# Two cross attentions: operand rows placed by DMA, and the score banks regrouped

### Which function is being tuned?

```python
# first cross attention: t, s run over 256 columns, kc = 8
q = _rope(proj(Wq, bq, x)); k = _rope(proj(Wk, bk, ctx)); v = proj(Wv, bv, ctx)
scores = einsum('bhqd,bhkd->bhqk', q, k) / sqrt(8)
out = einsum('bhqk,bhkd->bhqd', softmax(scores), v)
x = x + proj(Wo, bo, out)

# second cross attention: q, k, v all from x; ctx only gates the result
band = abs(idx[:, None] - idx[None, :]) <= 64
scores = where(band, einsum('bqhd,bkhd->bhqk', q, k) / sqrt(8), finfo.min)
o = softmax(scores) @ v @ w_out.T + b_out
x = x + (relu(o) * ctx) @ w_ct + b_ct
```

### What does the change do?

The operand tiles `qk` now hold four steps and two pairs. Selection matrices, the matmuls with them and the two ScalarE copies that followed are gone: SyncE issues 24 DMAs for each pair that write `hi` and `lo` rows of queries and keys to every fourth row of `qk`. The softmax denominators are no longer spread and inverted in each step. VectorE copies a step's raw output to SBUF; once for each pair four DMAs gather the denominators, ScalarE takes their logarithm and exponential, four DMAs spread the reciprocals, and GpSimd multiplies. The score banks become two double banks with one maximum reduction for each (two heads), and the transposed scores use one double bank in place of two. Projections use the small bank, one step apart; the keys' projection is done two pairs ahead. The bands are added ahead of the waits for operands.

```diff
-        ps_scores = [ps(f"ps_scores{v}", [P, 512]) for v in two]
-        ps_sT = [ps(f"ps_sT{v}", [P, 2, 2 * E]) for v in two]
+        ps_scores = [ps(f"ps_scores{v}", [P, 2, 512]) for v in two]
+        ps_sT = ps("ps_sT", [P, 2, 512])
         ps_small = ps("ps_small", [P, 512])
         ps_out = ps("ps_out", [P, 512])
...
+            def move_operands(c, at, which):
+                pair, v = c.body * 2 + at, at % 2
+                waits_apart(sp, core.passed, (lo_ready, 2 * pair + (2 if which == 0 else 1)))
+                if not (is_first(c) and at < 2):
+                    waits_apart(sp, core.passed, (sT_filled, 8 * pair - 8))
+                for u in range(UNITS):
+                    for part, source in enumerate((hi, lo, hi) if which == 0 else (hi, hi, lo)):
+                        sp.dma_start(every_fourth_row(qk[v][:, u, which, :].bitcast(F32), part),
+                                     source[v][ROW * u:ROW * u + ROW, which, :].bitcast(F32))\
+                          .then_inc(ops_loaded[v], 16)
...
+            def gather_denominators(c, at):
+                pair, v = c.body * 2 + at, at % 2
+                waits_apart(sp, core.passed, (out_freed, c.number(OUT, "O", 4 * at + 3) + 2))
+                waits_apart(sp, core.passed, (ln_ready, pair))
+                for u in range(UNITS):
+                    sp.dma_start(den[ROW * u:ROW * u + ROW, :], every_fourth_row(raw[v][:, u, :], 1))\
+                      .then_inc(den_loaded, 16)
+            def spread_reciprocals(c, at):
+                pair = c.body * 2 + at
+                waits_apart(sp, core.passed, (rec_ready, pair + 1))
+                waits_apart(sp, core.passed, (on_ready, pair))
+                for u in range(UNITS):
+                    sp.dma_start(every_fourth_row(rec_rows[:, u, :], 0), rec[ROW * u:ROW * u + ROW, :])\
+                      .then_inc(rec_loaded, 16)
+            def body(c):
+                for at in two:
+                    if not (is_last(c) and at == 1):
+                        move_operands(c, at + 1, 1)
+                    if not second and not is_last(c):
+                        waits_apart(sp, core.passed, (small_freed, c.number(SMALL, "V", at) + 1))
+                        next_context(c, at + 2)
+                    if not (is_first(c) and at == 0):
+                        gather_denominators(c, at - 1)
+                    if not (is_last(c) and at == 1):
+                        move_operands(c, at + 1, 0)
+                    if not (is_first(c) and at == 0):
+                        spread_reciprocals(c, at - 1)
+                    if second and not (is_first(c) and at == 0) and not (is_last(c) and at == 1):
+                        waits_apart(sp, core.passed, (gated_ready, c.body * 2 + at))
+                        next_context(c, at + 1)
+            move_operands(Clock(orders, 0), 0, 1)
+            move_operands(Clock(orders, 0), 0, 0)
...
-            def operands(c, j):
-                u, v = j % UNITS, (j // UNITS) % 2
-                fill(SMALL, c.number(SMALL, "QK", j))
-                pe.wait_ge(lo_ready, 2 * (c.body * 2 + j // UNITS) + 2)
-                pe.wait_ge(hi_ready, 2 * (c.body * 2 + j // UNITS) + 2)
-                for which in two:
-                    pe.matmul(ps_small[:, which * E:(which + 1) * E], sel[:, u, 2 * which, :], hi[v][:, which, :],
-                              start=True, stop=False)
-                    mm = pe.matmul(ps_small[:, which * E:(which + 1) * E], sel[:, u, 2 * which + 1, :],
-                                   lo[v][:, which, :], start=False, stop=True)
...
             def queries_and_maxima(c, j):
                 u, v = j % UNITS, (j // UNITS) % 2
-                pe.wait_ge(scores_freed, c.number(SCORES, "S", j, 3) + 1)
+                pe.wait_ge(scores_freed, c.number(SCORES, "S", j, 1) + 1)
                 fill(SMALL, c.number(SMALL, "QM", j))
-                pe.matmul(ps_small[:, 0:E], sel[:, u, 0, :], hi[v][:, 0, :], start=True, stop=False)
+                pe.matmul(ps_small[:, 0:E], ident_r[:, :], qk[v][:, u, 0, :], start=True, stop=False,
+                          skip_group_check=True)
                 for half in two:
-                    pe.matmul(ps_small[:, half * P:(half + 1) * P], mx[j % 2][:, half, :], ident_r[:, :],
-                              start=False, stop=False, skip_group_check=True)
-                pe.matmul(ps_small[:, 0:E], sel[:, u, 1, :], lo[v][:, 0, :], start=False, stop=True)\
-                  .then_inc(small_filled, 1)
+                    mm = pe.matmul(ps_small[:, half * P:(half + 1) * P], mx[j % 2][:, half, :], ident_r[:, :],
+                                   start=False, stop=True, skip_group_check=True)
+                mm.then_inc(small_filled, 1)
...
+            def scores(c, j, duo):
...
+                if u == 0 and duo == 0:
+                    pe.wait_ge(ops_loaded[v], 2 * OPERAND_LOADS * (c.body + at // 2 + 1))
                 for half in two:
...
-                        mm = pe.matmul(ps_scores[m][:, half * KW:(half + 1) * KW],
-                                       qk[j % 2][r, 0, half * P:(half + 1) * P],
-                                       qk[j % 2][r, 1, base(half):base(half) + KW], start=not second, stop=True,
+                        mm = pe.matmul(ps_scores[duo][:, m, half * KW:(half + 1) * KW],
+                                       qk[v][r, u, 0, half * P:(half + 1) * P],
+                                       qk[v][r, u, 1, base(half):base(half) + KW], start=not second, stop=True,
...
+            def scores_T_bands(c, j, duo):
+                wait(pe, exp_ready, 2 * c.step(j) + duo)
...
-                    if u == project_at(second) and not (is_last(c) and at == 1):
-                        project(c, at + 1, (at + 1) % 2)
-                    if u == 1 and not (is_last(c) and at == 1):
-                        project_v(c, at + 1, (at + 1) % 2)
-                    if u == 1 and not (is_first(c) and at == 0):
-                        output(c, at - 1)
-                    if second and u == 2 and not (is_first(c) and at == 0):
-                        gate_output(c, at - 1)
+                    queries_and_maxima(c, j)
                     if more:
-                        operands(c, j + 1)
+                        scores_bands(c, j + 1, 0)
+                    scores_T_bands(c, j, 0)
+                    if more:
+                        scores(c, j + 1, 0)
+                    scores_T(c, j, 0)
                     if not (is_first(c) and j == 0):
                         values(c, j - 1)
-                    queries_and_maxima(c, j)
+                    if u == 3 and not is_last(c):
+                        project(c, "Pk", at + 2)
+                    if u == 0 and not (is_last(c) and at == 1):
+                        project(c, "Pq", at + 1)
+                    if u == 1 and not (is_last(c) and at == 1):
+                        project_v(c, at + 1)
                     if more:
-                        pe.wait_ge(small_freed, c.number(SMALL, "QK", j + 1) + 1)
-                        scores(c, j + 1, 0)
-                    pe.wait_ge(small_freed, c.number(SMALL, "QM", j) + 1)
-                    scores_T(c, j, 0)
-                    scores_T(c, j, 1)
+                        scores_bands(c, j + 1, 1)
+                    scores_T_bands(c, j, 1)
                     if more:
                         scores(c, j + 1, 1)
+                    scores_T(c, j, 1)
+                    if u == 3 and not (is_first(c) and at == 0):
...
-            def keep_operands(c, j):
-                act.wait_ge(small_filled, c.number(SMALL, "QK", j) + 1)
-                act.activation(qk[j % 2][:, 0, :], ps_small[:, 0:E], ACT.Copy)
-                act.activation(qk[j % 2][:, 1, :], ps_small[:, E:2 * E], ACT.Identity, bias=onerow[:, 0:1])\
-                   .then_inc(small_freed, 1)
...
+            def reciprocals(c, at):
+                pair = c.body * 2 + at
+                act.wait_ge(den_loaded, 64 * pair + 64)
                 act.activation(lnden[:, :], den[:, :], ACT.Ln).then_inc(ln_ready, 1)
-                act.wait_ge(ln_ready, c.step(j) + 1)
+                wait(act, rec_loaded, 64 * pair)
+                act.wait_ge(ln_ready, pair + 1)
                 act.activation(rec[:, :], lnden[:, :], ACT.Exp, scale=-1.0).then_inc(rec_ready, 1)
...
+                    keep_queries(c, j)
+                    exps(c, j, 0)
                     if u == 1 and not (is_last(c) and at == 1):
-                        keep_v(c, at + 1, (at + 1) % 2)
-                    if second and u == 1 and not (is_first(c) and at == 0):
+                        keep_v(c, at + 1)
+                    if u == 1 and not (is_first(c) and at == 0):
+                        reciprocals(c, at - 1)
+                    exps(c, j, 1)
+                    if second and u == 3 and not (is_first(c) and at == 0):
                         relu(c, at - 1)
```

(184 more changed lines are left out.)

186 lines of the change are left out of this document (84 added, 102 removed).

### What does the profiler show before the change?

One profiled execution on the slowest core, in us unless ns is written; L12 is line 12 of the kernel. 1 busy time (PEld: TensorE's weight loads), 2 busy tenths in 40 slices (PEclk: granted clock), 3 DMA queues, 4 the chain that ended last, 5 costly groups with the idle time before them and its releaser, 6 DMA issues. The chain is left out here.

```text
span 4672.1 us, 80334 instructions
## 1 busy us (share of the span) xinstructions
PE 4007.8 (86%) x27413; PEld 2778.2 (59%) x27414; DVE 2293.5 (49%) x4683; ACT 2020.3 (43%) x4150; POOL 874.3 (19%) x1173
## 2 busy tenths in 40 slices
PE   5887788888879296999999999999699999998765
PEld 3655455555559264566666666666566666667765
DVE  7886466666643744434444444344254455543312
ACT  3443455555541010555555555555255555553111
POOL 1222111111100043322222222222011111110023
PEclk8787688788879555999999999999699999999877
DMA  1000000000000133200000000000000000001034
GB/s 46 0 0 9 14 6 4 4 4 6 4 18 29 56 97 100 74 0 0 0 0 0 0 0 0 0 0 1 16 6 4 6 4 4 4 6 63 29 118 135
DMA packets 84738, 101.55 MB, mean 22 GB/s; under 512 B 12066, under 2 KB 73134, under 8 KB 84640
## 3 DMA queue, kind: packets, MB, share of 16 engines
q1 hardware_dynamic: 75920, 80.44, 5.6%
q0 software_dynamic: 8720, 19.81, 1.6%
HBM read 69.14 MB, written 27.00 MB: 21 GB/s over the span
## 5 line engine op out<-in xcount | busy, mean ns | idle before, releaser
L1916 PE MATMUL d_ps_chunk<-d_w_qkv,d_xT 128*128 128x512 f32 x1536 | 714.2, 599 | 0.6 <-ACT d_xT L1999 0.6
L2118 DVE TENSOR_REDUCE d_ss<-d_sq 128x4 f32<-128x512 f32 x256 | 175.3, 685 | 766.6 <-ACT d_sq L2020 766.6
L1916 PEld LDWEIGHTS d_ps_chunk<-d_w_qkv,d_xT 128*128 128x128 f32 x1536 | 275.9, 191 | 258.1 <-issue 251.4
L1110 DVE TENSOR_REDUCE e_mx<-e_ps_scores 128x2 fp32r<-128x384 f32 x512 | 262.0, 554 | 295.7 <-PE e_ps_scores L865 295.6
L1110 DVE TENSOR_REDUCE b_mx<-b_ps_scores 128x2 fp32r<-128x512 f32 x512 | 330.1, 687 | 114.7 <-PE b_ps_scores L865 114.6
L2016 ACT ACTIVATE d_raw<-d_ps_chunk 128x512 f32<-128x512 f32 x256 | 152.9, 597 | 426.3 <-PE d_ps_chunk L1916 425.8
L1956 PEld LDWEIGHTS d_ps_heads<-d_pn,d_vv 64*128 64x128 f32 x2048 | 244.8, 194 | 98.5 <-issue 73.3
L1956 PE MATMUL d_ps_heads<-d_pn,d_vv 64*128 64x64 f32 x2048 | 262.3, 282 | 5.5 <-DVE d_pn L2139 4.2
L2082 POOL TENSOR_TENSOR d_rr<-d_ms,d_power 128x4 f32<-128x4 f32 x256 | 258.1, 1008 | 21.3
L981 ACT ACTIVATE b_pT<-b_ps_sT 128x1024 f32<-128x1024 f32 x256 | 248.0, 1021 | 4.6 <-PE b_ps_sT L881 4.0
L981 ACT ACTIVATE e_pT<-e_ps_sT 128x768 f32<-128x768 f32 x256 | 207.8, 812 | 88.5 <-PE e_ps_sT L881 72.1
(11 more groups left out here) (314 smaller groups left out, 8140.1 us busy)
## 6 DMA issues: line engine op xcount, KB each, us to landing
e_w_gu<-in_moe_w_gu SPq DMA_DIRECT2D x32, 352.0 KB
moe_rows<-s_rows SPq DMA_DIRECT2D x64, 128.0 KB, 2.0
d_w_qkv<-in_L1a_w_qkv SPq DMA_DIRECT2D x12, 512.0 KB, 9.4
e_w_gu<-in_moe_w_gu SPq DMA_DIRECT2D x8, 768.0 KB
e_w_down<-in_moe_w_down SPq DMA_DIRECT2D x32, 176.0 KB
x_rows<-in_x SPq DMA_DIRECT2D x8, 512.0 KB, 7.3
b_ctx<-in_ctx SPq DMA_DIRECT2D x32, 128.0 KB, 2.0
moe_x<-x_rows SPq DMA_DIRECT2D x1, 4096.0 KB, 13.6
```

Of the source, the lines that this page charges most:

```text
L1110: dve.tensor_reduce(mx[j % 2][:, :, ROW * n + 3 * X_D], ps_scores[n % 2][:, 0:2 * KW].rearrange("p (h k) -> p h k", h=2), AX.X, ALU.max, n ...
L1916: mm = pe.matmul(ps_chunk[c % 2][:, :], xT[q.parity][:, k, :], w_qkv[:, k, c * CHUNK:(c + 1) * CHUNK], start=(k == 0), stop=(k == 1))
L2118: dve.tensor_reduce(ss[c % 2][:, :], sq[c % 2][:, :, :], AX.X, ALU.add).then_inc(ss_ready, 1)
```

### What were the times without the change?

| what | where it is read | value |
|---|---|---|
| profiled execution, and its span | times, page part 1 | 4674.2 us, 4672.1 us |
| TensorE, VectorE, ScalarE, GpSimd busy | page part 1 | 86%, 49%, 43%, 19% |
| exponential of two heads, stages b and e (L981) | page part 5 | 1021 and 812 ns, 256 each |
| maxima of one head, stages b and e (L1110) | page part 5 | 687 and 554 ns, 512 each |
| starts of the four operand matmuls of a step in b (L833, L835) | timeline | 701.97, 702.08, 702.19, 702.31 us |
| the weighting of the values in a step of b (L896) | timeline | 1.07 us |
| two projections of the first attention (L815) at the lower clock | timeline | starts 714.10, 715.12, 715.97, 716.82 us |
| output projection of a pair of b (L905) | timeline | 1.09 us |
| wait for the first selection matrices (DVE L1068) in b | groups of the stage | 16.7 us |

### What happened to the run time?

The edit cost 3.4% of the run time.

The kernel with the change takes 4841.33 us (median of 3 runs, 4838.28 to 4846.46) against 4678.58 us: a ratio of 1.0344, 95% interval 1.0304 to 1.0385. It is 163 us slower.

The account below looks back on a forecast made before the run. Waits bound the first attention, TensorE the second; 96 us less in the first, 83 in the second and 10 for selection loads sum to 189 us less: 4490 us, range 4380 to 4610.

Parts of the forecast that it names:

- 83 less forecast: Second attention: TensorE, the limit at full clock, loses 2.6 us a pair over 32 pairs, 83 us less.
- 96 less forecast: First attention: projections no longer hold both score banks; a pair takes 24 us, 3 less, so 96 us for 32 pairs.
- The 10 us that I took off for the selection loads: Both stages: 16.7 us of waiting for selection loads go, against new clearing and first operand DMAs; 10 us less.
- the new DMAs would have a step of slack: Both attentions: DMAs for operands and denominators have about a step of slack and should stay off the path.
- the second attention would lose 0.65 us of TensorE work a step: Second attention: four operand matmuls, 0.11 us apart, and about 0.2 us of query matmuls go from each step.
- The way it would end slower: Second attention gets the lower clock, ScalarE waits for denominators: pairs of 28.5 us in either stage, 4750 us; slower 0.11.

### Why was the prediction wrong?

The main cause is that the change hung the loop of both attentions on DMAs that SyncE issues one after the other, in an order in which the ones needed first come late, and that with fewer matmuls in each step TensorE was granted the lower clock for most of the first attention: 0.64 in the change as made and 0.54 where no DMA was late, against 0.81 before, and 1.00 once matmuls whose result is thrown away (idle matmuls) filled its waits. With the DMAs given to two queues, those of the denominators put ahead of those of the keys, and idle matmuls in TensorE's waits, the same change takes 4399.72 us, 6% less than the kernel before and 442 us less than the change as made.

I forecast 4490 us, 189 less than before; it took 4841.33 us, 163 more. Of the difference about 190 us lie in the second attention (83 less forecast, 107 more measured) and 153 in the first (96 less forecast, 57 more measured). The 10 us that I took off for the selection loads did not show either: outside the two loops the profiled execution took 8 us more than before.

**That the new DMAs would have a step of slack: this step failed, and it decides the second attention.** A pair (two batches, 32 in each attention) takes four steps. I counted the engines' work and gave the queue no time. An issue holds SyncE for 0.59 us, and a pair has 33, 21.6 us with the gaps, in a pair that should last 24 to 25. The four gathers of the denominators stood behind twelve operand issues: ScalarE waited 4.5 us a pair for them (102.6 us in 23 pairs), TensorE 3.6 (82.6 in 23). Behind such a stop the granted clock fell to 0.50, for 6 and for 13 us in the two pairs that were read microsecond by microsecond; over the stage it went from 1.00 to 0.78. The Trainium skill tells of the same pattern ("TensorE: Matmul & The Clock Gate", section "HAM oscillation — how this bites in real kernels"): a loop that stops for a DMA in every tile is throttled anew in each. The trace agrees: 0.57 and then 0.50 behind a stop of 3.93 us. With a third of the operand DMAs and nothing else changed, the pair of the second attention fell from 30.7 to 22.4 us.

Place in the queue, and not bytes, is the reason. With the gathers put first on the one queue, the denominators were in time and the operands 5 us late, 30.5 us a pair. With the queries' operands on GpSimd's queue but the old order on SyncE (and idle matmuls), it was 29.8 us. With both it was 22.3, all bytes moved. The Trainium skill says in "DMA: Bandwidth & Descriptors", section "Rules for kernel authors", that issuing from several engines gives no bandwidth and only saves issue time of the sequencer. This case fits it: bandwidth was not what was short, since the engines' DMA share was 0.14 when the denominators were late and 0.20 when nothing was.

**That the second attention would lose 0.65 us of TensorE work a step: right, and too small.** Its steps without a stop took 5.6 us where I expected 6.2, and with DMAs in time the pair was 22.1 to 22.4 us where I expected 24.8. The trace before shows a part of it: from the first operand matmul of a step to the next work on TensorE went 0.67 us (3718.26 to 3718.93 us), and 1.30 in one step, where I counted 0.44. The rest is open.

**The way it would end slower** was named: the lower clock in the second attention too, and ScalarE waiting for denominators. Both came, the pairs at 29.1 and 30.7 us where I priced 28.5, and 4841 us where I had 4750. I gave it 0.11. The profile before had what was needed to give it more: TensorE's clock stood at 0.81 in a stage with short waits for maxima, and 33 issues on SyncE, at the 0.33 us that a context load held it, already made 11 us, nearly half a pair.

### What carries over to other kernels?

An engine that only issues DMAs has a time per issue and an order like any other: add up its issues and its waits for one round of the loop, and look for what stands in front of the transfer that is needed first. Work taken from TensorE can be worth nothing where the granted clock falls with it; when a stage already shows a clock below 1, price TensorE's part of the new loop at the lower clock throughout as well, and test with idle matmuls whether the clock is the limit. Where removing one suspect changes nothing, remove two: in the first attention each of two limits hid the other (28.8 and 29.3 us a pair with one removed, 21.4 with both).

### What did the runs show of the hardware?

- TensorE was busy for 8.43 of 8.50 us in the first attention and yet granted 0.50 all along, in the run with a third of the operand DMAs. Four f32 matmuls of 128 x 128 a step, put ahead of the wait for the maxima, brought the clock of that stage from 0.54 to 1.00.
- A DMA of 32 rows of 1 KB, every fourth partition, held SyncE for 0.59 us, a load of 128 rows 0.34; on GpSimd's queue the first kind took 0.53. The landing of the first kind came 1.8 to 1.9 us after the issue in the median of each of these runs, single ones up to 3.7; that of the 128 rows 2.0.
- ScalarE's evacuation of the values to every fourth column of a 32-column group took 420 and 414 ns (first and second attention) where the one to 8 columns side by side took 274.
